# A two-layer Perceiver block on one core: dense block products in the first attention, block transposes around a reciprocal, and half of the head exponents taken from PSUM

**Profile.** The page is one execution under the profiler, slowest core; times in us unless marked ns, Lnnn a source line. Parts: engine busy times, 40 slices in busy tenths (PEclk is TensorE's granted clock), DMA queues, the critical chain, the costliest instruction groups (busy, mean ns, idle before and its releaser), DMA issues.

```text
span 1372.0 us, 30836 instructions
## 1 busy us (share of the span) xinstructions
PE 1224.4 (89%) x11111; PEld 939.9 (69%) x11111; DVE 1028.9 (75%) x2226; ACT 605.6 (44%) x1339; POOL 313.3 (23%) x427
## 2 busy tenths in 40 slices
PE   2699999887799888888888999999977999999998
PEld 1477777665467666666665666777656888888887
DVE  6677776578444899999999999999976555555555
ACT  1255554434231555555555555555533333333322
POOL 3655555341002222222223232222220000000000
PEclk9599999978799999999999999999995999999999
DMA  9000000000000000000000000000000000000000
GB/s 304 7 2 0 0 0 0 1 1 1 0 0 0 13 13 9 11 9 11 9 11 4 2 1 0 0 0 0 0 2 0 1 8 8 8 8 8 8 8 8
DMA packets 9569, 16.33 MB, mean 12 GB/s; under 512 B 2166, under 2 KB 6822, under 8 KB 9136
## 3 DMA queue, kind: packets, MB, share of 16 engines
q1 hardware_dynamic: 9520, 15.68, 3.5%
HBM read 13.58 MB, written 2.10 MB: 11 GB/s over the span
## 4 chain that ended last, share of the span: by engine, by line
PE 59%; DVE 29%; issue 5%; ACT 2%; POOL 2%; DVEq 1%; DMA 0%; ACTq 0%; SPq 0%; POOLq 0%
DVE rd L954 8%; PE quad L1401 8%; DVE sm L943 6%; PE bank L1392 4%; PE bank L1394 4%; PE bank L1310 4%; PE bank L1393 4%; DVE probs L946 4%; PE bank L1301 3%; PE bank L1321 3%; PE quad L1249 3%; PE bank L1140 2%; PE bank L1142 2%; PE quad L1152 2%; PE bank L1324 2%
## 5 line engine op out<-in xcount | busy, mean ns | idle before, releaser
L954 DVE RECIPROCAL rd<-bank 128x256 f32<-128x256 f32 x128 | 224.2, 1752 | 11.6 <-PE bank L1324 11.5
L634 ACT ACTIVATE probsT<-bank 128x512 f32<-128x512 f32 (+1 forms) x256 | 152.2, 596 | 132.1 <-PE bank L1310 132.1
L1035 DVE SCALAR_TENSOR_TENSOR probs<-bank,cols_sb,probs 128x512 f32<-128x512 f32 x128 | 96.1, 751 | 140.2 <-ACT probs L672 140.2
L672 ACT ACTIVATE probs<-bank,cols_sb 128x512 f32<-128x512 f32 x128 | 87.9, 687 | 198.7 <-PE bank L1394 198.7
L1310 PE MATMUL bank<-id_sb,probs 128*128 128x128 f32 (+1 forms) x1024 | 136.8, 277 | 14.7 <-ACT probs L629 13.8
L1401 PEld LDWEIGHTS quad<-wdown,probs 128*128 128x128 f32 x1024 | 134.2, 191 | 11.6 <-DVE probs L1035 0.9
L1401 PE MATMUL quad<-wdown,probs 128*128 128x128 f32 x1024 | 135.0, 275 | 0.7 <-DVE probs L1035 0.7
L946 DVE TENSOR_TENSOR probs<-quad,sm 128x512 f32<-128x512 f32 (+1 forms) x256 | 131.4, 555 | 4.4
L1310 PEld LDWEIGHTS bank<-id_sb,probs 128*128 128x128 f32 (+1 forms) x1024 | 113.3, 140 | 27.3 <-issue 19.0
L496 POOL TENSOR_TENSOR big<-xT,hm_sb 128x256 f32<-128x256 f32 x128 | 75.7, 613 | 230.5 <-ACT xT L621 112.8
L943 DVE TENSOR_REDUCE sm<-quad 128x8 f32<-128x1024 f32 (+1 forms) x128 | 121.8, 951 | 7.4 <-PE quad L1282 6.7
(11 more groups left out here) (226 smaller groups left out, 2294.0 us busy)
## 6 DMA issues: line engine op xcount, KB each, us to landing
ctx_sb<-in_ctx SPq DMA_DIRECT2D x4, 768.0 KB, 9.0
ctxT_s<-in_ctxT SPq DMA_DIRECT2D x32, 96.0 KB, 1.9
x_sb<-in_x SPq DMA_DIRECT2D x4, 512.0 KB, 7.2
out<-x_sb SPq DMA_DIRECT2D x8, 256.0 KB, 2.0
wgu<-in_w_gate SPq DMA_DIRECT2D x1, 1024.0 KB
wgu<-in_w_up SPq DMA_DIRECT2D x1, 1024.0 KB
wdown<-in_w_down SPq DMA_DIRECT2D x1, 1024.0 KB
wqkv<-in_w_qkv SPq DMA_DIRECT2D x3, 192.0 KB
```

Source lines behind the costliest of these rows:

```text
L634: nc.scalar.activation(probsT[1 - b][0:keys, 4 * half:4 * half + 4, :], T_ps[half][0:keys, :].rearrange("p (h q) -> p h q", q=P), ID).then ...
L954: v.reciprocal(rd4[:, :], O_ps[:, 4 * S:8 * S]).then_inc(d_rden, 1)
```

**Old kernel.**

| what | value |
|---|---|
| time, 3 runs | 1373.69 us median (1373.37 to 1376.14) |
| profiled execution: its own time, span | 1373.81 us, 1372.0 us |
| busy over the span | PE 89%, DVE 75%, ACT 44%, POOL 23% |
| TensorE granted clock over the span | 0.951 |
| first attention, 36 to 243 us | PE busy 194.65, DVE 146.12, ACT 104.53, POOL 115.33, clock 0.92 |
| 16 heads over 128 keys, 470 to 715 us | PE busy 209.53, DVE 238.67, ACT 140.02, POOL 52.50, clock 1.00 |
| 16 heads over 65 keys, 715 to 975 us | PE busy 246.41, DVE 246.96, ACT 142.67, POOL 70.64, clock 1.00 |

**Computes.**

```python
# L0 cross attention, 2 heads of 64
kv = jnp.concatenate([xn @ Wkv.T, ln @ Wlkv.T], axis=1)      # 128 context keys, then 64 latents
attn = jnp.einsum('bhid,bhjd->bhij', qn, kn)
full_mask = jnp.pad(mask, ((0, 0), (0, m)), constant_values=True)
attn = jnp.where(full_mask[:, None, None, :], attn, -jnp.finfo(attn.dtype).max)
attn = jax.nn.softmax(attn, axis=-1)
out = jnp.einsum('bhij,bhjd->bhid', attn, v)
...
# L1 cross attention, 16 heads of 8, 128 keys
att = jnp.einsum('bhqd,bhkd->bhqk', Q, K) * SCALE
att = jax.nn.softmax(att, axis=-1)
out = jnp.einsum('bhqk,bhkd->bhqd', att, V)
...
# L1 block attention, 16 heads of 8: 64 tokens and one global token, 65 keys
attn = jnp.einsum('bhqd,bhkd->bhqk', q, k) * scale
attn = jax.nn.softmax(attn, axis=-1)
out = jnp.einsum('bhqk,bhkd->bhqd', attn, v)
```

**Modification.** In the first attention, the latent values of both batches are one product and one block of 128 key rows, with the other batch's 64 columns masked, so that a query row has 256 key columns; the four products of values with 64 latent keys become two with 128. In the 16-head attentions the reciprocal goes through 32x32 block transposes: VectorE transposes the sums, takes the reciprocal of one column in 32 (8 columns), and transposes that back, spread over 32. Over 128 keys, four of the eight head slots have their maximum subtracted by ScalarE, as the bias of an exponent that reads PSUM. ScalarE takes the remaining exponents at the end of their own slot, where it did so in the course of the next one.

```diff
-NK0 = M + S
+NK0 = 2 * M
+        SHIFTED = (4, HP)
@@ act_tile_slot
-                    nc.scalar.activation(pT0[s][:, 0:2 * P], T3_ps[:, 0:2 * P], ID)
-                    nc.scalar.activation(pT0[s][0:S, 2 * P:4 * P], T3_ps[0:S, 2 * P:4 * P], ID).then_inc(a_pTs, 1)
+                    nc.scalar.activation(pT0[s], T3_ps[:, :], ID).then_inc(a_pTs, 1)
@@ act_slot
-                if live(c - 1):
-                    act.wait_ge(d_sub, u)
-                    keys = KEYS[which(k, c - 1)]
-                    nc.scalar.activation(probs[1 - b][:, :, 0:keys], probs[1 - b][:, :, 0:keys], EXP).then_inc(d_exp, 1)
                 for half in range(2):
...
+                    if half == 0 and live(c) and which(k, c) == 0:
+
+                        act.wait_ge(d_nmx, u + 1)
+                        for h in range(SHIFTED[0], HP):
+                            ins = nc.scalar.activation(probs[b][:, h, :], quad[:, h // 2, h % 2 * M:(h % 2 + 1) * M], EXP,
+                                                       bias=sm[b][:, h:h + 1])
+                        ins.then_inc(d_direct, 1)
+                if live(c):
+                    act.wait_ge(d_sub, u + 1)
+                    at = which(k, c)
+                    nc.scalar.activation(probs[b][:, 0:SHIFTED[at], 0:KEYS[at]], probs[b][:, 0:SHIFTED[at], 0:KEYS[at]],
+                                         EXP).then_inc(d_exp, 1)
@@ dve_tile_slot
-                    v.tensor_copy(qkl[c % 4][:, 0:256], QL_ps[:, 0:256])
-                    v.tensor_copy(qkl[c % 4][0:S, 256:512], QL_ps[0:S, 256:512]).then_inc(a_raw, 1)
+                    v.tensor_copy(qkl[c % 4][:, 0:384], QL_ps[:, 0:384]).then_inc(a_raw, 1)
@@ dve_tile_besides
-                    v.tensor_scalar(mneg[:, :], mask_sb[:, :], -1.0, -NEG, ADD, MUL).then_inc(mask_ready, 1)
+                    v.tensor_scalar(mneg[:, :, 0:M], mask_sb[:, :].rearrange("p (t k) -> p t k", k=M), -1.0, -NEG, ADD, MUL)
+                    v.tensor_scalar(mneg[:, :, M:NK0], sel2_sb[:, :].unsqueeze(1).to_broadcast([2, TILES, P]), -1.0, -NEG,
+                                    ADD, MUL).then_inc(mask_ready, 1)
@@ dve_slot
-                    v.tensor_reduce(sm[b][:, 0:HP].rearrange("p (g h) -> p g h", g=4), sc, AX_X, MAX).then_inc(d_nmx, 1)
+                    v.tensor_reduce(sm[b][:, 0:HP].rearrange("p (g h) -> p g h", g=4), sc, AX_X, MAX, negate=True).then_inc(d_nmx, 1)
                     dve.wait_ge(d_nmx, u + 1)
+                    banks = SHIFTED[which(k, c)] // 2
                     for h in range(2):
-                        ins = v.tensor_tensor(probs[b][:, h::2, 0:keys], sc[:, :, h, :], spread(sm[b][:, h:HP:2], keys), SUB)
+                        ins = v.tensor_tensor(probs[b][:, h:2 * banks:2, 0:keys], sc[:, 0:banks, h, :],
+                                              spread(sm[b][:, h:2 * banks:2], keys), ADD)
...
-                    v.reciprocal(rd4[:, :], O_ps[:, 4 * S:8 * S]).then_inc(d_rden, 1)
-                    dve.wait_ge(d_rden, u - 1)
+                    v.transpose(den4[:, :], O_ps[:, 4 * S:8 * S]).then_inc(d_rden, 1)
+                    dve.wait_ge(d_rden, 3 * u - 5)
+                    v.reciprocal(rden8[:, :], den4[:, 0::32]).then_inc(d_rden, 1)
+                    dve.wait_ge(d_rden, 3 * u - 4)
+                    v.transpose(rd4[:, :], spread(rden8[:, :], 32)).then_inc(d_rden, 1)
+                    dve.wait_ge(d_rden, 3 * u - 3)
@@ pe_tile_slot
-                        mm(S0_ps[:, h, 0:M], sel2_sb[:, :], mneg[:, bass.ds((u - 3) * M, M)], start=True,
+                        mm(S0_ps[:, h, 0:NK0], sel2_sb[:, :], mneg[:, bass.ds(u - 3, 1), :], start=True,
                            stop=False, skip_group_check=True)
...
                     for h in range(2):
-                        d = slice(h * HD0, (h + 1) * HD0)
-                        for b in range(2):
-                            tok = slice(b * S, (b + 1) * S)
-                            mm(OY_ps[d, tok], kvc[c % 4][:, b, P + h * HD0:P + (h + 1) * HD0],
-                               pT0[s][:, h * P + b * S:h * P + (b + 1) * S], start=True, stop=False)
-                            ins = mm(OY_ps[d, tok], qkl[c % 4][0:S, 256 + b * P + h * HD0:256 + b * P + (h + 1) * HD0],
-                                     pT0[s][0:S, (2 + h) * P + b * S:(2 + h) * P + (b + 1) * S], start=False, stop=True)
+                        mm(OY_ps[h * HD0:(h + 1) * HD0, 0:P], qkl[c % 4][:, 256 + h * HD0:256 + (h + 1) * HD0],
+                           pT0[s][:, (2 + h) * P:(3 + h) * P], start=True, stop=False, skip_group_check=True)
+                    for b in range(2):
+                        for h in range(2):
+                            ins = mm(OY_ps[h * HD0:(h + 1) * HD0, b * S:(b + 1) * S],
+                                     kvc[c % 4][:, b, P + h * HD0:P + (h + 1) * HD0],
+                                     pT0[s][:, h * P + b * S:h * P + (b + 1) * S], start=False, stop=True,
+                                     skip_group_check=True)
                     ins.then_inc(a_oT, 1)
...
-                    mm(QL_ps[:, 0:256], lnT[s], wqkv0[:, 0:256], start=True, stop=True)
-                    for b in range(2):
-                        ins = mm(QL_ps[0:S, 256 + b * P:256 + (b + 1) * P], lnT[s][:, b * S:(b + 1) * S],
-                                 wqkv0[:, 256:384], start=True, stop=True)
-                    ins.then_inc(a_proj, 1)
+                    mm(QL_ps[:, 0:384], lnT[s], wqkv0[:, :], start=True, stop=True).then_inc(a_proj, 1)
@@ pe_slot
                     if live(c - 1):
                         pe.wait_ge(d_sub, u)
+                        if which(k, c - 1) == 0:
+                            pe.wait_ge(d_direct, u)
```

More of the change, by code:

```diff
@@ L106, in perceiver_kernel @@
         mask_sb = sb("mask_sb", [2, TILES * M], U8)
-        mneg = sb("mneg", [2, TILES * M], BF16)
+        mneg = sb("mneg", [2, TILES, NK0], BF16)
         wkv0 = sb("wkv0", [CC, 2 * C])
@@ L224, in perceiver_kernel @@
         rd4 = sb("rd4", [P, 4 * S])
+        den4 = sb("den4", [P, 4 * S])
+        rden8 = sb("rden8", [P, 8])
         on4 = pairs("on4", [P, 4, P])
@@ L267, in perceiver_kernel @@
         d_y, d_xb, d_upd, d_ys, d_vp = sem("d_y"), sem("d_xb"), sem("d_upd"), sem("d_ys"), sem("d_vp")
+        d_direct = sem("d_direct")
         d_gtok, d_bq, d_vbias, d_bias = sem("d_gtok"), sem("d_bq"), sem("d_vbias"), sem("d_bias")
@@ L1096, in pe_tile_slot @@
                     for h in range(2):
-                        nc.tensor.transpose(T3_ps[:, h * P:(h + 1) * P], p0[s][:, h, 0:M], ident_ap)
-                        ins = nc.tensor.transpose(T3_ps[0:S, (2 + h) * P:(3 + h) * P], p0[s][:, h, M:NK0], ident_ap)
+                        for i in range(2):
+                            ins = nc.tensor.transpose(T3_ps[:, (2 * i + h) * P:(2 * i + h + 1) * P],
+                                                      p0[s][:, h, i * M:(i + 1) * M], ident_ap)
                     ins.then_inc(a_pT, 1)
@@ L1118, in pe_tile_slot @@
                                start=False, stop=True, skip_group_check=True)
-                            ins = mm(S0_ps[tok, h, M:NK0], qT0[q][d, tok], kT0[q][d, tok],
+                            ins = mm(S0_ps[tok, h, M + b * S:M + (b + 1) * S], qT0[q][d, tok], kT0[q][d, tok],
                                      start=False, stop=True, skip_group_check=True)
@@ L1298, in pe_slot @@
                     else:
+                        pe.wait_ge(d_v, UNITS // 2)
                         pe.wait_ge(d_ys, (c - 7) // 2 + 2 * t + 1)
```

**Outcome.** Change in run time: -5.6%.

The changed kernel takes 1297.9 us (median of four runs, 1294.71 to 1299.1) against 1374.29 us before: a ratio of 0.9439, 95% interval 0.9419 to 0.9459. The profiled execution's span fell from 1372.0 to 1295.9 us, by 76.1 us, at a mean granted clock of 0.957 (0.951 before).

What follows compares the result with a forecast made beforehand. It took TensorE to set the pace in the first attention and over 65 keys, VectorE over 128 keys. Gains of 25, 20 and 4 us sum to 49 us, giving 1324 us, with a range of 1300 to 1352.

Steps and rivals of the forecast that it cites:

- The value products: First attention: six of eight products remain, two of them wider, about 1.5 us in all, so 0.5 to 0.6 us goes.
- The latent projection: First attention: one product of 384 columns should end about 0.35 us sooner in each tile.
- The second mask fill: Start of the first attention: a second mask fill costs some 3 us, taken off the 28 us gained over 32 tiles.
- Over 128 keys a slot: 16-head stage, 128 keys: about 4.5 us a slot, 0.35 us less over some 60 slots, 20 us.
- The loop named: 128 keys: turns, four exponents and copies serialising to 5.8 us a slot lose 55 us, about 1400 us; slower 0.03.
- VectorE was to fall to 3.6 us a slot: 128 keys: with transposes, small reciprocal and half-width subtractions, VectorE falls to some 3.6 us, under TensorE's busy 4.1 us.
- The forecast's own terms: 128 keys, VectorE: reciprocal 1.75 us becomes two transposes of 0.42 and 0.15 us; two subtractions go from 0.69 to about 0.42.
- ScalarE came to 3.28 us: 128 keys: four PSUM exponents, each like a 0.37 us activation with bias, bring ScalarE to about 3.7 to 4.1 us.
- Over 65 keys the shorter reciprocal: 65 keys: TensorE already 95% busy, mostly 98%; VectorE's saving of 0.75 us a slot nearly all off path, worth 4 us.

**Why the prediction was right or wrong.**

The direction was right and the size too small: 1324 us with a range from 1300 us was forecast, and 1297.9 us measured. The main cause of the gain is the order of the first attention's value products, the small products of values with turned exponents. Before, products over 128 and over 64 key rows (the partitions that a product sums over) alternated, and at every change TensorE started the next product only 0.26 us later; the change makes all of them 128 rows. Put in an order with one change of rows instead of seven, the old kernel's same eight products took 0.78 us instead of 2.06, and the kernel 1337.4 us instead of 1373.5: 36 of the 76 us without any product being merged. A third order with five changes took 1.78 us. Most of what sorting saved is the fewer changes; the rest, some 0.44 of 1.28 us by an estimate from these three times, is that the two heads' products ran side by side once their rows were equal and they stood close together.

- **The value products were to lose 0.5 to 0.6 us a tile, the stage 25 us.** This step failed. It took the 0.26 us that each of the eight old products took (2.06 us in all) as the price of a product and multiplied by the six that remain. In truth it was the price of a product beside one of another row count, and it went for all of them. They lost 1.46 us (2.06 to 0.60) and the stage 45.6 us. The profile before held the warning: a product that streams 64 columns took 0.26 us to the next start, nearly the 0.29 us of the projection's products that stream 128 (two of them from 135.16 to 135.74).
- **The latent projection was to end 0.35 us sooner.** Right: 1.18 us became 0.81, both to the recorded end. With it the tile fell from 6.73 to 5.03 us (the first four take 8.6 to 10.7 us in both kernels, so not all 32 tiles gain that), where VectorE is busy 96.65 of 100 us (80 to 180 us) and sets the pace in TensorE's place: TensorE's recorded share there is 98% too, but the chain of work from 100 to 130 us runs almost wholly over VectorE. The second mask fill, put at 3 us, took VectorE 1.21 us.
- **Over 128 keys a slot was to fall from 4.87 to about 4.5 us, 20 us.** Right in size: 4.55 us and 20.7 us. The loop named is there: in 200 us TensorE waits 12.8 us for the copy of the keys before its output products. But the four exponents that read PSUM gave little: with VectorE subtracting for all eight head slots the kernel took 1301.86 us, 4 us more. With the whole-width reciprocal put back instead, this stage went from 289.0 to 307.8 us. The transposes carry this stage's gain.
- **VectorE was to fall to 3.6 us a slot.** Right: 200.66 of 251 us at 4.55 us a slot is 3.64. The forecast's own terms add up to less, 3.4 us (97% of 4.87, less 0.76 for the reciprocal and 0.54 for the subtractions); the reciprocal with its transposes took 1.10 us, not 0.99. ScalarE came to 3.28 us (180.90 of 251), below the 3.7 to 4.1 forecast, mostly because four exponents in a row take 1.14 us, not four times 0.37.
- **Over 65 keys the shorter reciprocal was to be off the path, worth 4 us.** This step failed too: 13.0 us. TensorE's busy share of 97 to 98% was read as a floor. A slot fell from 3.98 to 3.79 us, by about 5%, more than the idle share of 2 to 3%, and TensorE did the same products at a recorded share of 99%; so part of what was recorded as busy before was room. Before, the chain left TensorE once in each pair of slots:

```profile
821.81 0.60 PE bank L1350 x4
822.41 0.02 issue
822.43 0.04 ACT v L611
...
822.71 0.64 ACT probs L629
823.35 0.12 issue
823.47 1.08 PE bank L1310 x8
```

After, the same piece of the stage is TensorE alone:

```profile
809.63 0.58 PE bank L1369 x4
810.21 0.12 PE quad L1295 x4
810.33 0.50 PE quad L1300 x16
810.83 0.26 PE bank L1309
```

The first shape suggests that moving the exponents ahead of the copy of values is enough. It isn't: with that move alone the stage took 254.9 us (253.9 before), the chain passing to VectorE's reciprocal. With the move and the four exponents but the whole reciprocal it took 256.8 us. Only with the transposes as well did it fall, to 242.0 us without the four exponents and 240.9 us with them. Whether the transposes need the new order, too, wasn't run.

**What to carry to other kernels.**

Price a small matmul from start to next start, and hold it against the same shape elsewhere: where products of different row counts alternate, sort them before merging or dropping any, and keep products for different halves of the output partitions next to each other. A busy share of 98% on a pipelined TensorE isn't a floor; follow the chain for one period and see where it leaves the engine. When two engines' chains are nearly equal, taking one off may bring nothing until the other is shortened as well, as over 65 keys here, so test parts together, not only alone.

**What the runs showed of the hardware.**

- A change between products of 128x64 and 64x64 weights held the next start back: 0.26 us from start to start where the rows alternated, against 0.12 us for a second product of the same rows and the same half (0.38 us for two, in the order with five changes). The Trainium skill, in the page "TensorEngine Tiling (Array Packing)", section "Key Properties", says that changing the tiling mode, not just the tile, drains TensorE; these runs agree, and give the price.
- Products of the same rows for the two halves of the output partitions ran side by side, their records 0.01 us apart: eight took 0.78 us with four of each row count together, where an estimate without overlap gives 1.22. It hung on their order: with the two heads' latent products apart, the second head started 0.27 us later, and six products took 0.87 us instead of 0.60.
- Adding to the PSUM region that the product ahead has just written cost nothing that shows: 0.27 us from a head's latent product to its first context product, both where they follow directly and where another head's product stands between them.
- On VectorE the reciprocal of 128x256 elements took 1.75 us, that of 128x8 took 0.20 us, and a 32x32-block transpose of 128x256 elements 0.45 us from PSUM and 0.45 us from a broadcast operand in SBUF. From the first transpose to the product after the second, 1.31 us pass (560.61 to 561.92), before 1.79 us (600.29 to 602.08).
- With the exponents alone moved, the granted clock dipped again and again over 128 keys: 0.91 to 0.97 in the stretches between 500 and 780 us, where the kernel before had 1.00. In one dip, from 518.4 to 521.8 us, it was 0.61, between full speed (2.4 GHz) and half (1.2 GHz); in the 3.4 us ahead of it TensorE had been busy 1.88 us. A slot with a dip took 1.3 to 1.8 us more than its neighbours, once 2.8, and the stage 325.6 us instead of 309.7. The kernels without the four exponents and with the whole reciprocal each had one such slot at the end of this stage, at a granted clock of 0.63 and 2.6 us longer than its neighbours. What brings the clock down wasn't isolated.
